# Attention squares moved by head: eight transfers of 256 KB a unit in place of sixteen of 128 KB

## What was changed

A unit's squares go in 8 transfers of 256 KB. Each takes one head's block of 32 partitions, whole rows of 2048 elements, and spreads every row over four neighbouring partitions of `pM`. Partition 4s + r of `pM` then holds key 512r + 32n + s in block n, where it was partition 32r + s; the order of the keys in `xM`, and with it in V, follows, and so do the two places where head 1 is written for TensorE to turn. The two semaphores of a buffer count heads and no longer halves of the keys: the first four transfers of a unit wait for head 0's squares, the last four for head 1's, and `bias` of a head waits for that head's transfers. In units 0 and 15 all four wait for both halves of head 0's turning.

```diff
--- before.py
+++ after.py
@@ -238,12 +238,16 @@
 
             return sum(2 if w in TURNED else 3 for w in range(u))
 
-        def wait_for_squares(queue, u, r):
-
-            if u in TURNED:
-                queue.wait_ge(squares, squares_before(u) + r // 2 + 1)
-            else:
-                queue.wait_ge(squares, squares_before(u) + r // 2 + 2)
+        def moved_before(u, h):
+
+            return 64 * sum(h == 0 or w not in TURNED for w in range(u % 2, u, 2))
+
+        def wait_for_squares(queue, u, h):
+            queue.wait_ge(squares, squares_before(u) + (3 if h else 2 if u in TURNED else 1))
+
+        def move_head(queue, u, h, i):
+            queue.dma_start(pM[:, u % 2, h, i].rearrange("p n q -> p (n q)"), prob[u % 2][h][32 * i:32 * i + 32, :]
+                            ).then_inc(moved[u % 2][h], 16)
 
         def rotate(queue, pair):
             wait_for_keys(queue, pair, (0, 1))
@@ -287,18 +291,12 @@
                     sp.wait_ge(pv_done, u - 1)
                 elif u == 1:
                     sp.wait_ge(proj_done, done_at["T", 1, 3])
-                for r in range(4):
-                    if r % 2 == 0:
-                        wait_for_squares(sp, u, r)
-                    for i in range(2 if u == LAST else 4):
-                        if u in TURNED:
-                            sp.dma_start(pM[32 * r:32 * r + 32, u % 2, 0, i].rearrange("p n q -> p (n q)"),
-                                         prob_all[32 * i:32 * i + 32, u % 2, 0, MV * r:MV * r + MV]
-                                         ).then_inc(moved[u % 2][r // 2], 16)
-                        else:
-                            sp.dma_start(pM[32 * r:32 * r + 32, u % 2, :, i].rearrange("p h n q -> p h (n q)"),
-                                         prob_all[32 * i:32 * i + 32, u % 2, :, MV * r:MV * r + MV]
-                                         ).then_inc(moved[u % 2][r // 2], 16)
+                for h in range(1 if u in TURNED else 2):
+                    for i in range(4):
+                        if i == 0 or u == LAST:
+                            wait_for_squares(sp, u, h)
+                        if u < LAST or i < 2:
+                            move_head(sp, u, h, i)
 
             rotate_half(sp, 0, 0)
             for h in range(2):
@@ -363,7 +361,7 @@
             pair_up(1, 2, (w1_in,), 32)
             for r in range(4):
                 pool.wait_ge(xT_in[r], 16)
-                nc.gpsimd.tensor_copy(xM[:].rearrange("p (n r k) -> p r n k", n=NB, r=4)[:, r],
+                nc.gpsimd.tensor_copy(xM[:].rearrange("p (n k r) -> p r n k", n=NB, r=4)[:, r],
                                       xT[:, MV * r:MV * r + MV].rearrange("p (n k) -> p n k", n=NB)
                                       ).then_inc(xM_done, 1)
             pair_up(2, NPAIR, (wk_in,), 32)
@@ -449,8 +447,9 @@
                 if u == 0:
                     pe.wait_ge(tables_act, 6)
                     wait_for_all(pe, [("T", 1, c) for c in range(4)])
-                for part in range(2):
-                    pe.wait_ge(moved[u % 2][part], 128 * (u // 2 + 1))
+                for h in range(2):
+                    if moved_before(u + 2, h):
+                        pe.wait_ge(moved[u % 2][h], moved_before(u + 2, h))
                 for n in range(NB):
                     if u == LAST and n % 4 == 0:
                         pe.wait_ge(turned_out, n // 4 + 1)
@@ -650,7 +649,7 @@
                     if u == 2 and h == 1:
                         dve.wait_ge(exp_done, 2)
                     else:
-                        dve.wait_ge(moved[u % 2][half], 128 * (u // 2))
+                        dve.wait_ge(moved[u % 2][h], moved_before(u, h))
                 c0 = P * qt + S - HALF * (half + 1)
                 vec.tensor_tensor_reduce(prob[u % 2][h][:, HALF * half:HALF * half + HALF],
                                          sc_ps[:, 2 * h:2 * h + 2].rearrange("p a b -> p (a b)"),
@@ -882,7 +881,7 @@
                 if u in TURNED and h == 1:
                     if u:
                         act.wait_ge(scored, 4 * (NPAIR - 2))
-                    to = (mixed_last if u else mixed_first).rearrange("p (n r k) -> p r n k", n=NB, r=4)
+                    to = (mixed_last if u else mixed_first).rearrange("p (n k r) -> p r n k", n=NB, r=4)
                     scores = scores.rearrange("p (r n k) -> p r n k", n=NB, r=4)
                 sca.activation(to, scores, ACT.Exp, bias=neg_max[:, u % 2, h:h + 1],
                                scale=neg_p[:, 2 * (u // 2) + h:2 * (u // 2) + h + 1], accum_out=row_sum[:, u % RING, h:h + 1]).then_inc(exp_done, 1)
@@ -937,14 +936,10 @@
                     empty(job)
                 if u % 2:
                     logarithm(u + 5)
-            for r in range(4):
-                if r % 2 == 0:
-                    wait_for_squares(act, LAST, r)
-                    act.wait_ge(pv_done, LAST - 1)
-                for i in range(2, 4):
-                    act.dma_start(pM[32 * r:32 * r + 32, LAST % 2, 0, i].rearrange("p n q -> p (n q)"),
-                                  prob_all[32 * i:32 * i + 32, LAST % 2, 0, MV * r:MV * r + MV]
-                                  ).then_inc(moved[LAST % 2][r // 2], 16)
+            act.wait_ge(pv_done, LAST - 1)
+            wait_for_squares(act, LAST, 0)
+            for i in range(2, 4):
+                move_head(act, LAST, 0, i)
             copy_output(LAST - 1)
             sca.preload_act_table_set("sqrt_and_others")
```

## What the kernel has to compute

```python
q, k = _rope(q, c, s), _rope(k, c, s)
scores = jnp.einsum('bhqd,bhkd->bhqk', q, k) * SCALE
kb = -p * jnp.log1p(a * dist)
attn = jax.nn.softmax(scores + kb[None], axis=-1)
out = jnp.einsum('bhqk,bhkd->bhqd', attn, v)
x = _layernorm(x + out.transpose(0, 2, 1, 3).reshape(Bb, Ss, H * D) @ out_w.T)
x = _layernorm(x + jnp.einsum('bsi,oi->bso', x, jnp.sign(weight)))
```

## The kernel as it stood

| | us |
|---|---|
| time, median of 3 runs (lowest to highest) | 242.95 (242.28 to 243.03) |
| the profiled execution's own time | 241.58 |
| its span on the slowest core (all cores: 236.2 to 239.8) | 239.8 |
| TensorE matmul busy | 209.2 (87%) |
| VectorE busy | 193.5 (81%) |
| ScalarE busy | 156.0 (65%) |
| GpSimd busy | 127.3 (53%) |
| share of the DMA queue q1 in the span of 16 DMA engines | 69.8% |
| copies `prob` to `pM` on the SP queue: 224 of 128 KB, 24 of 64 KB; median from issue to landing | 2.4 and 2.1 |
| copies of the keys (`rot`): 10 of 576 KB, 12 of 288 KB; median from issue to landing | 3.8 and 2.6 |

### Profiler output for the unedited kernel

How to read it: one execution, slowest core, us unless ns; L and a number is a source line. 1 busy time by engine, 2 the same in 40 slices (tenths; PEclk the granted TensorE clock), 3 DMA queues, 4 the chain that set the end, 5 groups by cost and what they waited for, 6 DMA issues and landing times.

```text
span 239.8 us, 4747 instructions; the slowest of 8 cores (236.2 to 239.8 us)
## 1 busy us (share of the span) xinstructions
PE 209.2 (87%) x1756; PEld 136.9 (57%) x1756; DVE 193.5 (81%) x312; ACT 156.0 (65%) x196; POOL 127.3 (53%) x68
## 2 busy tenths in 40 slices
PE   7877799996999999999999999999796979694781
PEld 3333365462675757575657665766464746483661
DVE  5989698768898988888888888897989798986054
ACT  2689788979369746975697569755963566362121
POOL 8950799484580996089707990599149910000000
PEclk9999999997999999999999999999999999999995
DMA  2667247558879978988798879978988787878400
GB/s 82 178 186 228 103 149 159 174 127 204 231 177 299 207 166 204 306 196 202 160 281 222 201 165 241 277 181 204 242 256 205 164 202 166 203 181 219 121 3 22
DMA packets 26502, 44.93 MB, mean 187 GB/s; under 512 B 5488, under 2 KB 8944, under 8 KB 25840
## 3 DMA queue, kind: packets, MB, share of 16 engines
q1 hardware_dynamic: 25232, 42.90, 69.8%
q10 hardware_dynamic: 1248, 1.74, 2.5%
HBM read 3.59 MB, written 0.13 MB: 16 GB/s over the span
## 4 chain that ended last, share of the span: by engine, by line
PE 35%; SPq 24%; DVE 17%; issue 11%; ACT 8%; DMA 5%; DVEq 0%; ACTq 0%
SPq L299 20%; PE o_ps L458 12%; PE sc_ps L439 11%; PE g_ps L399 5%; DVE prob_t L655 5%; PE g_ps L403 4%; SPq L295 4%; DMA pM_t<-prob_t 4%; ACT prob_t L887 3%; DVE prob_t L677 2%; PE g_ps L480 2%; ACT toe_t L872 1%; DVE prob_t L588 1%; ACT v_t L805 1%; DMA prob_t<-positions 1%
## 5 line engine op out<-in xcount | busy, mean ns | idle before, releaser
L655 DVE CUSTOM_DVE_ANT_0 prob_t<-sc_ps,toe_t 128x1024 f32<-128x1024 f32 x64 | 76.6, 1214 | 22.5 <-PE sc_ps L439 13.5
L887 ACT ACTIVATE prob_t<-prob_t,neg_max_t,neg_p_t 128x2048 f32<-128x2048 f32 x30 | 62.6, 2089 | 40.3 <-DVE neg_max_t L663 40.2
L677 DVE STREAM_TRANSPOSE prob_t<-prob_t 128x1024 f32<-128x1024 f32 (+1 forms) x46 | 70.3, 1554 | 4.3 <-ACT prob_t L887 4.3
L439 PE MATMUL sc_ps<-raw_t 64*128 64x512 f32 x256 | 64.2, 619 | 10.1 <-DVE neg_max_h_t L655 8.2
L382 POOL TENSOR_TENSOR raw_t<-raw_t,rope_t_t 128x1152 f32<-128x1152 f32 x14 | 37.0, 2642 | 53.4 <-DMA rot_t<-raw_t 53.4
L458 PEld LDWEIGHTS o_ps<-pM_t,v_t 128*64 128x64 f32 x1024 | 55.7, 137 | 15.1 <-issue 14.9
L458 PE MATMUL o_ps<-pM_t,v_t 128*64 128x128 f32 x1024 | 59.4, 274 | 4.7 <-DMA pM_t<-prob_t 4.7
L439 PEld LDWEIGHTS sc_ps<-raw_t 64*128 64x128 f32 x256 | 23.5, 188 | 30.6 <-issue 26.9
L403 PEld LDWEIGHTS g_ps<-wv_t,xM_t 128*128 128x128 f32 x256 | 31.2, 192 | 15.2 <-issue 14.0
L386 POOL TENSOR_TENSOR raw_t<-raw_t,rot_t 128x1152 f32<-128x1152 f32 x14 | 37.0, 2646 | 1.1
L383 POOL TENSOR_TENSOR rot_t<-rot_t,rope_t_t 128x1152 f32<-128x1152 f32 x14 | 37.1, 2650 | 0.0
(11 more groups left out here) (96 smaller groups left out, 123.1 us busy)
## 6 DMA issues: line engine op xcount, KB each, us to landing
pM_t<-prob_t SPq DMA_DIRECT2D x224, 128.0 KB, 2.4
rot_t<-raw_t SPq DMA_DIRECT2D x10, 576.0 KB, 3.8
rot_t<-raw_t SPq DMA_DIRECT2D x12, 288.0 KB, 2.6
pM_t<-prob_t SPq DMA_DIRECT2D x24, 64.0 KB, 2.1
xT_t<-xT ACTq DMA_DIRECT2D x4, 256.0 KB, 5.9
v_t<-wv SPq DMA_DIRECT2D x2, 256.0 KB, 4.2
wo_t<-wo SPq DMA_DIRECT2D x2, 256.0 KB, 5.5
pM_t<-prob_t ACTq DMA_DIRECT2D x8, 64.0 KB, 3.2
```

What stands on the lines that cost most here:

```text
L439: mm = nc.tensor.matmul(sc_ps[:, 2 * h + c], k[rows, qt, HALF:HK], k[rows, half, W * c:W * c + W], start=True, stop=True)
L655: vec.tensor_tensor_reduce(prob[u % 2][h][:, HALF * half:HALF * half + HALF], sc_ps[:, 2 * h:2 * h + 2].rearrange("p a b -> p (a b)"), toe ...
L677: vec.transpose(prob[u % 2][h][:, c0:c1], prob[u % 2][h][:, c0:c1]).then_inc(squares, 1)
L887: sca.activation(to, scores, ACT.Exp, bias=neg_max[:, u % 2, h:h + 1], scale=neg_p[:, 2 * (u // 2) + h:2 * (u // 2) + h + 1], accum_out=ro ...
```

## Expected

TensorE was taken to bound the kernel to about 150 us, then the SP queue's issues; minus 3.9 us before the last units, about 1 us between and about minus 0.3 at the start made minus 5 us: 238.0 us, range 235.5 to 241.5.

## Measured

The edit cost 10.6% of the run time.

The changed kernel took 268.06 us, median of 4 runs (265.65 to 268.98), against 242.99 us; the ratio is 1.106, with a 95% interval of 1.100 to 1.112. It is slower, where 238.0 us was forecast.

A forecast was written before the change was run, and what follows sets the result against it.

The forecast's parts named there:

- the sum: Whole kernel: the gains before the last units, in the units between and at the start total minus 5 us, giving 238 us.
- The SP queue's issues set the pace, not the bytes: SP queue after about 150 us: a copy costs about 0.63 us whatever its size, so halved issues take 5 us a unit.
- the 9.7 us that were forecast: DMA engines: about 1.2 us for each 256 KB, 9.7 us a unit, plus some 1.4 us for keys, within 12 us.
- The queue was relieved, as forecast: SP queue: copies and keys fit into a unit of 12 us, so the queue's backlog goes.
- The gain of 3.9 us before the last units: times_v of unit 14: its 3.89 us wait for squares goes, as they land near 216 us; minus 3.9 us.
- The 0.3 us forecast for the start: Copy of unit 0: waits for both halves, but four long transfers replace sixteen; about minus 0.3 us.
- The 1 us forecast for the units between: Between 150 and 219 us: VectorE is busy 10.76 of 12 us, so only about 1 us comes back.
- TensorE paces the middle: Up to about 150 us: TensorE is busy 10.00 of 10 us, so a faster copy gives nothing there.
- The opposite way: 256 KB transfers reading 32 partitions take 1.6 us or more, over 14 us a unit; kernel near 260 us; slower 0.12.

## Looking back

### Why the prediction was wrong

The changed kernel was 25 us slower than before in its first measurement (268.1 against 243.0 us), where a gain of 5 us was forecast. What the change itself costs is 7 to 10 us of that, and its main cause is the new order of the keys, not the transfers. The order makes three writes strided by four elements (16 bytes): GpSimd's copies to `xM` at the start and ScalarE's exponential of head 1 in the first and in the last unit. With only this order put into the kernel before, it took 258.3 us against 249.8, +8.4 us of the +9.8 us that the whole change cost on that chip (259.6 us). With the order taken back and all of the transfers kept, the kernel took 250.5 against 249.8 us there and 252.8 against 253.9 us on another chip. The other 15 us or more came with a low granted clock of TensorE on some cores; why they had it stays open (see below).

**The step that failed first: the sum had no term for the order of the keys.** It counted transfers, waits and bytes, and put the changed writes of `xM` and of head 1's exponential at nothing without a reason. The two pieces were measured apart. The copies alone cost 2.75 us: on a core with its clock near full the four of them took 4.87 us where 2.27 had been measured in the kernel before, VectorE's small operations beside them 3.62 instead of 1.97, and the first scores came about 3 us later. The exponentials alone cost 4.64 us: each took 4.1 us instead of 2.1, and TensorE waited 2.0 us longer for the first and 1.9 us longer at the last.

**"The SP queue's issues set the pace, not the bytes" was half right.** The prediction read this from transfers of 64 KB and 128 KB costing the queue the same 0.63 us, and so put eight transfers at 5 us of issuing a unit. Its own rows give that for 64 KB alone (16 in 10.09 us); for 128 KB they give 0.73 us (64 in 46.67 us, with no wait between them). At 256 KB an issue took 1.1 us, so that a unit took the queue 8.7 us, not 5, against 11.5 before. The bytes of a unit moved in 10.0 to 10.5 us at about 200 GB/s, near the 9.7 us that were forecast. The queue was relieved, as forecast: with the new transfers and the old order of the keys it waited 15.8 us for squares between 169 and 218 us on one core, where it had waited 0 and 3.5 us on two cores of the kernel before.

**The gain of 3.9 us before the last units was mis-sized.** The mechanism was right: with the new transfers the wait was gone on all eight cores of three profiles, and the queue had idle time. But 3.89 us was the wait of one core, the one on the page. On the other seven cores it was 0 to 1.52 us, and four of them had none. The next slowest core, with no wait at all, had a span of 238.3 us against that core's 239.8, so taking the whole wait away was worth 1.5 us at most. In the time the transfers without the new order gave nothing that can be measured (+0.7 and -1.1 us). The 0.3 us forecast for the start went the other way: `times_v` of unit 0 waited 0.4 to 1.3 us for its four long transfers, where it had waited 0.2 to 0.4 us for sixteen short ones. The 1 us forecast for the units between was not measured by itself.

**Right:** TensorE paces the middle, and a core at full clock did its units there in the same 12 us. **The opposite way was named for the wrong reason.** It was a transfer of 1.6 us or more, with head 1's bias waiting for the last one of each unit. Eight transfers moved in 10.0 to 10.5 us, 1.3 us each, and among the waits of a core at full clock there was none of VectorE for them.

**The other 15 us or more, for which the prediction had no term either, stay open.** In the first rounds the ratio was 1.106, in later rounds on one chip 1.039. The times of the first rounds come from cores at a granted clock near 0.86 with spans of 261 to 267 us, while the other cores of the same runs had 241 to 248 us; the profiled run of before had no such core. The low clock needs neither the transfers nor the order: in later rounds the kernel before had four cores at 0.82 to 0.83 in one run of seven (264.1 us), and the changed kernel had none below 0.88 in six. But in the first rounds the changed kernel had such cores in all five of its recorded executions and the kernel before at most in one of five, so that the change makes them likelier on some chips is not excluded.

### What to carry to other kernels

A change of layout has to be priced at every producer and consumer of the layout. Look for each access pattern that goes from a contiguous inner dimension to a strided one, even if it runs once; at the start and at the end nothing covers it. Before counting on a wait that a page shows, read it on all cores: the page is of the slowest core, and a wait that one core has is worth no more than that core's distance from the next slowest. When a queue's cost per transfer seems not to change with size, divide the same kind of row for both sizes, take the queue's own waits out of it first, and double the size once before concluding that the bytes are free.

### What the runs showed of the hardware

- ScalarE's exponential of 128 x 2048 float32 takes 2.08 us with contiguous output in runs of 32 elements and 4.06 to 4.17 us when each output lies 16 bytes after the last. GpSimd's copy of 128 x 512 goes from 0.61 us (up to 1.21 us where VectorE's operations fell into it) to 1.08 us (up to 1.72 us). No other step was tried. The Trainium skill, in "SBUF — State Buffer", section "Door 1: The DMA port swizzle", has SBUF in lines of 16 bytes, and each access that crosses to a new line pays; by that rule every write here pays, and the trace agrees. The same box has 4 float32 strided for free; a step of exactly 4 was not free here.
- VectorE's four operations of 32 x 64 elements took 1.93 to 1.97 us together beside GpSimd's contiguous copies and 2.68 to 4.63 us beside the strided ones, over the eight cores of either profile. On one core one of the four took 2.97 us and the shortest 0.18. The same page of the Trainium skill, section "SBUF: two separate sides", says that VectorE and GpSimd share a pair of ports that one holds for a whole instruction while the other stands. The growth fits that; no row shows the port itself.
- Eight transfers that read 32 partitions each and write 128 moved 2.1 MB at about 200 GB/s; sixteen that write 32 took the queue 11.5 us for the same bytes, 182 GB/s. The Trainium skill ("SBUF — State Buffer", "Door 1: The DMA port swizzle") has bandwidth depend on the ports that the partitions reach, 8 of 16 for 32 partitions, about 218 GB/s. Both averages lie below that, but slices of 0.6 us with several transfers under way reached 348 to 365 GB/s, so it was no ceiling for the queue as a whole; what binds a single transfer was not isolated.
- The low clock of the first profile is flat: 0.81 in every window of 24 us from 84 to 204 us on core 6 and core 7, between TensorE's levels of 1.2 and 2.4 GHz, and eight matmuls of scores took 2.39 us instead of 1.99. Cores 4 and 5 of the same die stood at 1.00 from 84 to 156 us and at 0.93 to 1.00 after. The Trainium skill, "TensorE: Matmul & The Clock Gate", section "Seeing it yourself", knows a limit of current at 13/16, or 0.812, for a whole die. The value agrees with the trace; that the whole die has it doesn't.
